# A cross-attention kernel: the exponential's table loaded by a one-column activation ahead of the attention loop

**Profiler page.** One profiled execution on the slowest core, in us unless ns is written; L12 is line 12 of the kernel. 1 busy time (PEld: TensorE's weight loads), 2 busy tenths in 40 slices (PEclk: granted clock), 3 DMA queues, 4 the chain that ended last, 5 costly groups with the idle time before them and its releaser, 6 DMA issues.

```text
span 1657.1 us, 46369 instructions
## 1 busy us (share of the span) xinstructions
PE 1479.4 (89%) x15627; PEld 883.9 (53%) x15842; DVE 1207.2 (73%) x1942; ACT 1051.5 (63%) x1863; POOL 820.3 (50%) x700
## 2 busy tenths in 40 slices
PE   6887999999999998776999799999999999879998
PEld 6533555555555555635455355555555555565554
DVE  6388776777777775788999777777777767485565
ACT  2456787877777786364455777777787777561111
POOL 5002666666666666000899466666665666660000
PEclk9999999999999999988999899999999999998999
DMA  8010000000000000400000100000000000020000
GB/s 265 23 55 1 1 0 0 0 0 0 0 0 0 0 0 1 178 0 11 1 1 1 53 0 0 0 0 0 0 0 0 0 0 0 6 109 0 1 14 13
DMA packets 5848, 30.43 MB, mean 18 GB/s; under 512 B 841, under 2 KB 2889, under 8 KB 3625
## 3 DMA queue, kind: packets, MB, share of 16 engines
q1 hardware_dynamic: 5796, 29.70, 5.2%
HBM read 28.65 MB, written 1.05 MB: 18 GB/s over the span
## 4 chain that ended last, share of the span: by engine, by line
POOL 44%; issue 29%; PE 15%; DVE 7%; ACT 2%; POOLq 1%; DMA 1%; SPq 0%; DVEq 0%; ACTq 0%
POOL r_w L374 36%; POOL r_w L383 4%; PE psum L1012 2%; PE psum L1013 2%; POOL r_w L387 2%; POOL r_ctx L383 2%; PE psum L1011 2%; PE psum L1044 1%; DMA r_w<-in_kcos 1%; POOLq L373 1%; PE psum L1047 1%; PE psum L1046 1%; DVE pr L1121 1%; PE psum L707 1%; POOL r_ctx L387 1%
## 5 line engine op out<-in xcount | busy, mean ns | idle before, releaser
L374 POOL TENSOR_TENSOR r_w<-pr 128x512 bf16<-128x512 f32 x512 | 566.0, 1107 | 434.4 <-ACT pr L509 421.9
L509 ACT ACTIVATE pr<-psum 128x512 f32<-128x512 f32 x768 | 459.5, 598 | 203.5 <-PE psum L849 125.1
L866 PE MATMUL psum<-v,pr 128*128 (+1 forms) x3072 | 373.9, 194 | 20.4 <-DVE r_ctx L1185 19.5
L870 PE MATMUL psum<-v,r_w 128*128 (+2 forms) x3328 | 384.6, 193 | 0.0
L1142 DVE TENSOR_REDUCE mxp<-psum 128x1 f32<-128x404 f32 x512 | 288.3, 576 | 129.0 <-PE psum L825 120.6
L866 PEld LDWEIGHTS psum<-v,pr 128*128 128x128 bf16 x3072 | 290.1, 98 | 126.4 <-issue 64.6
L868 PE MATMUL psum<-v,pr 128*128 (+1 forms) x3072 | 356.6, 194 | 0.0
L849 PE MATMUL psum<-r_q,k 65*128 (+2 forms) x832 | 318.7, 383 | 12.4 <-DVE mxp L1142 2.0
L870 PEld LDWEIGHTS psum<-v,r_w 128*128 128x128 bf16 (+1 forms) x3328 | 309.8, 99 | 0.0
L868 PEld LDWEIGHTS psum<-v,pr 128*128 128x128 bf16 x3072 | 282.3, 98 | 51.1 <-issue 1.7
L825 PE MATMUL psum<-k,r_q 128*128 (+1 forms) x1024 | 270.9, 345 | 38.5 <-ACT r_w L499 32.1
(11 more groups left out here) (249 smaller groups left out, 2299.2 us busy)
## 6 DMA issues: line engine op xcount, KB each, us to landing
r_q<-in_wq SPq DMA_DIRECT2D x2, 2048.0 KB, 21.8
r_q<-in_kcq SPq DMA_DIRECT2D x2, 1536.0 KB, 21.0
r_w<-in_ff SPq DMA_DIRECT2D x3, 1024.0 KB, 9.2
r_q<-in_down SPq DMA_DIRECT2D x2, 1088.0 KB, 10.3
r_w<-in_gate SPq DMA_DIRECT2D x2, 1056.0 KB, 5.9
r_q<-in_up SPq DMA_DIRECT2D x2, 1056.0 KB, 6.5
r_ctx<-in_wo SPq DMA_DIRECT2D x1, 2048.0 KB, 31.8
r_q<-in_wo SPq DMA_DIRECT2D x1, 2048.0 KB, 12.8
```

What stands on the lines that cost most here:

```text
L374: nc.gpsimd.tensor_tensor(exp_low[0:rows, slot, :], exp_f[slot][0:rows], exp_high[slot][0:rows], ALU.subtract).then_inc(low_pool[l], 1)
L509: nc.scalar.activation(exp_f[SLOT_OF[t]][0:ROWS[t]], psum[0:ROWS[t], BANK_OF[t], :], ACT.Exp).then_inc(exp_done[l], 1)
L866: pe.matmul(psum[:, 4, at:at + V1], high, vt[:, 0:V1], start=t == 0 and j == 0, stop=False, skip_group_check=True)
L870: last = pe.matmul(psum[:, 4, at:at + V1], low, vt[:, 0:V1], start=False, stop=t == LT - 1, skip_group_check=True)
```

**Starting point.**

| what | value |
|---|---|
| time, median of 3 runs | 1662.58 us (1659.11 to 1672.57) |
| time of the profiled execution | 1659.19 us |
| its span | 1657.1 us |
| TensorE matmul busy | 1479.4 us, 89% |
| VectorE busy | 1207.2 us, 73% |
| ScalarE busy | 1051.5 us, 63% |
| GpSimd busy | 820.3 us, 50% |

**Reference program.**

```python
q_hk = (hidden_q @ Wq.T).reshape(b, s, H, K)
q_big = jnp.einsum('bshk,hkq->bshq', q_hk, w_kc_q)
q_r = jnp.einsum('bshq,hqr->bhsr', q_big, W_qr)
k_r = jnp.einsum('bld,hdr->bhlr', kv_rope, W_kr)
scores = jnp.einsum('bhsr,bhlr->bhsl', q_r, k_r)
attn = jax.nn.softmax(scores, axis=-1)
ctx_c = jnp.einsum('bhsl,bld->bhsd', attn, kv_rope)
```

**Patch.** A helper `load_table` in ScalarE's program runs a function on one column of a constant and waits for it. Two places that did this inline now call it; a third call, with the exponential, stands in `exponentials(l)` ahead of the first blocks of the maxima and of the loop, so once in each layer.

```diff
         @block.scalar
         def _(act):
+            loaded = [0]
+
+            def load_table(function):
+
+                loaded[0] += 1
+                nc.scalar.activation(sm[:, 1, 0:1], ident[:, 0:1], function).then_inc(act_step, 1)
+                act.wait_ge(act_step, loaded[0])
+
...
+                load_table(ACT.Exp)
                 for n in range(AHEAD):
                     for c in range(MN):
                         if (n, c) == FIRST_ROW:
...
-            nc.scalar.activation(sm[:, 1, 0:1], ident[:, 0:1], ACT.Sqrt).then_inc(act_step, 1)
-            act.wait_ge(act_step, 1)
+            load_table(ACT.Sqrt)
...
-            nc.scalar.activation(sm[:, 1, 0:1], ident[:, 0:1], ACT.Silu).then_inc(act_step, 1)
-            act.wait_ge(act_step, 2)
+            load_table(ACT.Silu)
```

**Predicted.** The prediction took the ring between TensorE's scores and ScalarE's exponentials, sharing three banks, to bind the attention loop. Removing the load would save 0.74 us a step, 44 us over 60 steps, giving 1618 us, range 1595 to 1648 us.

**After the run.** The kernel now needs 2.9% more time.

The kernel with the change took 1713.19 us in the median of 4 runs (1707.81 to 1716.4), the kernel before 1666.82 us in 4 runs beside it. The ratio is 1.0291, 95% interval 1.0252 to 1.0329: slower by 2.9%, though ScalarE is busy 75 us less.

The account below looks back on a forecast made before the run.

Parts of the forecast that it names:

- 34 to 53 us of gain: Attention loops: a step should lose between 0.56 and 0.89 us, 34 to 53 us over 60 steps.
- The load leaves the loop body: Attention loop: with the exponential's table loaded before it too, the body needs no load; 60 loads, 77.0 us in all.
- The load delays the first exponential by 0.89 us: Next tile's scores: exponential could start at 390.83, but the load holds ScalarE until 391.72; TensorE then waits 0.50 us.
- the ring of TensorE's scores and ScalarE's exponentials: Attention loop: these share three banks and bind the 16.24 us step, no engine being full; loss 0.56 to 0.89 us.
- the term of 0.74 us a step: Attention loop: value taken for what a step loses, between 0.56 and 0.89 us; 44 us in all.
- the strongest way to the other side: Loop body: compiler keeps the load; two activations and loads added ahead, under 4 us; about 1665 us; chance 0.12.

**Why the prediction was wrong.**

I forecast 1618 us and 34 to 53 us of gain; the kernel lost 46 us of time, 1713.19 against 1666.82.

The main cause is GpSimd getting ahead of VectorE. With the table load gone, ScalarE's exponential of tile 2 comes 0.68 us sooner after that of the last tile, so GpSimd's low part of tile 2 starts 0.21 us before VectorE's low part of tile 1 instead of 0.56 us after it. VectorE's instruction then takes 1.38 us instead of 0.68, and the third block reduction, the row of maxima and what TensorE does behind it come 0.79 us later. The step grew from 16.24 to 16.98 us. Keeping GpSimd's instruction behind VectorE's with a semaphore wait, with nothing else changed, brought the changed kernel from 1713.19 to 1667.5 us (1.0036 of the kernel before).

Point by point:

- *The load leaves the loop body*: right. 60 loads became none there, with a one-column activation and its load ahead of each of the two attentions. I had given 0.12 to the chance that it stays, which the Trainium skill's page "ScalarE activation tables: per-element evaluation and per-set limits", section "Table sets in the compiler and the runtime", suggests with its rule of placement per block. For a loop that is entered with the right table and uses no other, this kernel's trace shows no load in the body.
- *The load delays the first exponential by 0.89 us, and TensorE with it*: the first delay was real (the first exponential now starts 1.04 us after that of the last tile, not 1.90). TensorE's wait of 0.5 us for ScalarE's copy went too, but waits of 0.20 and 1.00 us for VectorE took its place.
- *What binds is the ring of TensorE's scores and ScalarE's exponentials, so a step loses 0.56 to 0.89 us by the load*: this is the step that failed, and with it the term of 0.74 us a step, or 44 us. The idle time of TensorE behind the load was taken for the price of the load, but the path to the row of maxima ran through VectorE as well: comparisons, two block reductions, a low part, a third reduction. In the kernel before, TensorE waited 0.2 us in each step for that last reduction, and ScalarE's copy of the row began 0.12 us after the exponential ahead of it: both paths ended together. Without the load, and with GpSimd's instruction kept behind VectorE's, the step was 16.29 us against 16.24: taking the load off ScalarE was worth nothing there. When VectorE's comparisons were halved, the kernel with the load fell to 1630.87 us (a step of 15.89 us), and only then, with GpSimd kept behind, did leaving out the load bring 22 us more, 1609.16 us.
- *An engine that finishes sooner can only help*: not said, but assumed, as the strongest way to the other side was at 1665 us. The kernel before already showed the lengths that such a meeting makes: GpSimd's 128x512 subtraction took 1.04 us alone and 1.46 us where it began within VectorE's low part. No such row entered the prediction.

The path through VectorE was itself long because of GpSimd, in the kernel before too. VectorE's last comparison took 1.09 us in a step, waiting for GpSimd's low part of tile 12, and 0.37 us ahead of the loop, where GpSimd stood idle:

```profile
142.33 0.37 DVE L1154 TENSOR_TENSOR r_w<-r_w 128x404 bf16<-128x404 bf16 x1
```

That the load acted as a mere delay was tested as well. A copy of 128x1600 elements in its place gave 1664.89 us. One 0.16 us shorter gave 1741.55 us: VectorE's last comparison, though it started first, then waited for two of GpSimd's low parts and not for one, and took 1794 ns in the mean and not 1045. What decides between the two cases stays open.

The profiled spans differ by 48.6 us. From the first copy of a row to the last, the two attentions grew by 52.3 us, and all else shrank by 3.7. Of the 52.3 us the step of 16.98 us against 16.24 gives 44 us over 60 steps. The rest lies in a few steps that took longer, up to 18.40 us; in the two longest (18.40 and 18.16 us) the last comparison took 2.09 us.

**What to carry to other kernels.**

Before work is taken off an engine, look at what follows it: an engine that runs ahead hands its work on sooner, and the order in which two others start can turn. Where VectorE and GpSimd both read SBUF, compare each instruction's length with the length that it has alone, note which of the two engines is on the path to the next wait, and fix the order with a semaphore instead of leaving it to timing. And when an idle stretch has two paths that end together, count the gain of shortening one as nothing until the other has been followed back.

**What the runs showed of the hardware.**

- VectorE's 128x512 subtraction, with both inputs in SBUF, took 0.68 us alone. Where GpSimd's had started ahead, it ended 0.55 us after GpSimd's end: it took 1.37 to 1.41 us with GpSimd about 0.2 us ahead (53 steps of the changed kernel) and 0.98 us with GpSimd 0.61 us ahead (the kernel with the shorter copy). Its length follows from the two starts.
- A VectorE instruction that waits for one of GpSimd's can be passed by the next one. The last comparison, 128x404 bfloat16, took 0.37 us with GpSimd idle, 1.09 us behind one GpSimd instruction and 2.09 us behind two, although it had started 0.83 us ahead of the second. Over half of the columns it took 972 and 1846 ns in the mean. So the order of the recorded starts does not tell how every meeting ends.
- The time is not monotone in ScalarE's work at that place: with none 1713.19 us, with a copy of 1365 ns 1741.55 us, with one of 1527 ns 1664.89 us, and with the table load of 1283 ns, which unlike the copies did not overlap the activations around it, 1662 to 1667 us.
- A table load took 1283 ns each time, and ScalarE's next exponential started within 0.01 us of its end. The Trainium skill, page "ScalarE: Activation LUTs", section "What ACT_TABLE_LOAD costs", puts a switch to another set of functions at about 2.66 us, of which 1283 ns are the load and 1380 ns a drain. The load agrees, the drain does not show. The loads in the loop brought the same table again; the one ahead of the first attention of the changed kernel came after a square root, and there 1.31 us passed between the end of one activation and the start of the next:

```profile
132.38 0.60 ACT L468 ACTIVATE r_q<-psum 128x512 bf16<-128x512 f32 x1 [1.58 <-PE psum L770]
133.00 1.28 ACT L411 ACT_TABLE_LOAD   x1
134.29 0.20 ACT L411 ACTIVATE sm<-ident 128x1 f32<-128x1 f32 x1
```
